# The middle of a ViT block: ternary scales, gated rows, value blocks and the scan reordered

**Trace summary.** One profiled execution on the slowest core, in us unless ns is written; L12 is line 12 of the kernel. 1 busy time (PEld: TensorE's weight loads), 2 busy tenths in 40 slices (PEclk: granted clock), 3 DMA queues, 4 the chain that ended last, 5 costly groups with the idle time before them and its releaser, 6 DMA issues.

```text
span 112.6 us, 2775 instructions
## 1 busy us (share of the span) xinstructions
PE 87.4 (78%) x1092; PEld 74.3 (66%) x1092; DVE 67.9 (60%) x190; ACT 45.8 (41%) x103; POOL 58.2 (52%) x87
## 2 busy tenths in 40 slices
PE   4988998779899995687629912999999999954600
PEld 2448897667696584567328801998999999943400
DVE  5257853673737789364484507947954766996540
ACT  0294800422523653461700023589563892263300
POOL 7003275030699007999999992029862290552210
PEclk9999999999999999999996799599999999999555
DMA  3999998899982100120000000000000000002011
GB/s 86 377 319 304 228 250 96 88 163 378 293 258 62 24 6 6 38 55 9 0 0 0 0 3 0 0 0 6 0 6 0 0 0 3 0 5 79 15 44 49
DMA packets 9933, 9.15 MB, mean 81 GB/s; under 512 B 3648, under 2 KB 8896, under 8 KB 9920
## 3 DMA queue, kind: packets, MB, share of 16 engines
q1 hardware_dynamic: 8384, 7.52, 26.8%
q10 hardware_dynamic: 1536, 1.44, 4.4%
HBM read 7.91 MB, written 0.52 MB: 75 GB/s over the span
## 4 chain that ended last, share of the span: by engine, by line
PE 35%; POOL 23%; DVE 12%; SPq 12%; issue 6%; DMA 4%; ACT 3%; POOLq 1%; DVEq 0%
PE bank L348 28%; POOL w_lo L1297 5%; POOL w_lo L1338 4%; POOL ternary_space L1331 4%; DMA wg_row<-in_L_attn_Wg_dram 4%; SPq L298 4%; PE bank L340 3%; POOL x L1384 3%; POOL hb_space L1387 3%; DVE early L1129 2%; PE bank L450 2%; SPq L294 2%; SPq L301 2%; POOL rstd L1302 1%; SPq L302 1%
## 5 line engine op out<-in xcount | busy, mean ns | idle before, releaser
L348 PE MATMUL bank<-early_r 128*128 128x256 f32 x88 | 12.8, 295 | 1.2 <-DVE early_r L921 0.7
L348 PEld LDWEIGHTS bank<-early_r 128*128 128x128 f32 x88 | 11.4, 197 | 1.8 <-DVE early_r L921 1.0
L348 PE MATMUL bank<-proj_in,early 128*128 128x256 f32 x32 | 9.6, 455 | 3.2 <-DVE early L1022 3.2
L340 PE MATMUL bank<-cst,early 128*128 128x128 f32 x44 | 7.5, 288 | 5.3 <-DVE early L1129 3.9
L854 ACT ACTIVATE ff_space<-bank,b1c 128x256 f32<-128x256 f32 x16 | 8.1, 506 | 6.4 <-PE bank L348 6.4
L1307 POOL TENSOR_TENSOR rstd<-var,neg_half 128x1 f32<-128x1 f32 x7 | 3.9, 553 | 12.7 <-DVE var L1164 12.7
L340 PEld LDWEIGHTS bank<-cst,early 128*128 128x128 f32 x44 | 5.1, 146 | 7.5 <-DVE early L1129 4.3
L348 PEld LDWEIGHTS bank<-proj_in,early 128*128 128x128 f32 x32 | 6.9, 226 | 4.8 <-issue 3.4
L450 PEld LDWEIGHTS bank<-AT,early 128*32 128x32 f32 x240 | 4.3, 109 | 6.8 <-ACT early L775 3.6
L450 PE MATMUL bank<-AT,early 128*32 128x64 f32 x240 | 6.4, 224 | 2.7 <-ACT early L775 2.7
L775 ACT ACTIVATE early<-turned_rows 128x64 f32<-128x64 f32 x16 | 4.1, 256 | 10.6 <-DVE turned_rows L958 10.4
(11 more groups left out here) (141 smaller groups left out, 243.4 us busy)
## 6 DMA issues: line engine op xcount, KB each, us to landing
ff_space<-in_L_attn_W_dram SPq DMA_DIRECT2D x2, 1024.0 KB, 9.4
early<-in_x_dram SPq DMA_DIRECT2D x3, 512.0 KB, 7.1
early<-in_L_tok_W_dram ACTq DMA_DIRECT2D x3, 256.0 KB, 3.3
x<-in_L_tok_pos_emb_dram ACTq DMA_DIRECT2D x4, 128.0 KB, 8.9
out_dram<-early SPq DMA_DIRECT2D x4, 128.0 KB
cst<-in_consts_dram SPq DMA_DIRECT2D x1, 456.0 KB, 5.0
a_in<-in_L_attn_A_dram SPq DMA_DIRECT2D x1, 256.0 KB, 9.7
proj_in<-in_L_attn_Wb_dram SPq DMA_DIRECT2D x1, 256.0 KB, 10.9
```

Of the source, the lines that this page charges most:

```text
L340: return nc.tensor.transpose(dst, src, ident if identity is None else identity)
L348: ins = nc.tensor.matmul(dst, lhs[i][a], rhs[i][b], start=first and n == 0, stop=last and n == len(passes) - 1, skip_group_check=check)
```

**Timings so far.**

| | us |
|---|---|
| median of 3 runs | 114.76 |
| lowest and highest | 113.72, 115.32 |
| the profiled execution: time | 114.38 |
| the profiled execution: span | 112.6 |
| granted TensorE clock, mean | 0.932 |
| busy: PE, DVE, POOL, ACT | 87.4, 67.9, 58.2, 45.8 |

**Task.**

```python
h = patches(x) @ tok_W.T + tok_b + pos_emb              # (B, T, D)
scores = h @ Wg + bg; m = top_k(scores, T // 4)         # mask
xn = layernorm(h, ln1_w, ln1_b)
attn = softmax(q @ k.T / 4) @ v @ Wo                    # 16 heads of 16, k and v shared
for t in range(T): s = tanh(s @ A.T + xn[t] @ Wb); y[t] = s @ Wc + Dp * xn[t]
x2 = h + (attn + y) * m + h * skip_gate * (1 - m)
xn2 = layernorm(x2, ln2_w, ln2_b)
r = layernorm(h + x2 + gelu(xn2 @ W1 + b1) @ W2 + b2)
xq = quantise_rows(r @ Hadamard, 4 bits)
wq = ternary(ffn_weight) * mean(abs(ffn_weight), axis=1)
out = layernorm(r + xq @ wq.T)
```

**Patch.** Nothing of the computation is changed; order, engines and buffers are.

- SyncE asks for the gate inputs (`bg_col`, `sg_col`, `wg_row`) ahead of the norm weights, and places the values in `v_blocks`, a view of the new tensor `late_r`, without waiting for the scores.
- VectorE makes the ternary scales after `turn(4)`; the softmax maximum and shift of one half stand together between two turns; residuals 0 and 1 stand before the last turns; the low part of the ternary weights stands after `turn(14)`.
- TensorE takes scores one step earlier, and the ternary transposes in the scan, into bank 3; `mix_states(1)` and `mix_states(2)` go later.
- ScalarE makes the gated rows and takes the gelu function once early; W2's high parts and the Hadamard copy go later.
- GpSimd loses the gated rows and takes the power ahead of the last pair of W2 low parts.

```diff
+        table = sb("table", [P, 1])
-        xn_hi_space = sb("xn_hi_space", [P, C * R], F32R)
-        xn_lo_space = sb("xn_lo_space", [P, C * R], F32R)
-        (xn2_hi,), (xn2_lo,) = carve(xn_hi_space, (2, C, D)), carve(xn_lo_space, (2, C, D))
+        late_r = sb("late_r", [P, 4 * C * R], F32R)
+        xn2_hi, xn2_lo, h2T_hi, h2T_lo = carve(late_r, (2, C, D), (2, C, D), (NT, C, P), (NT, C, P))
+        v_blocks = late_r[:].bitcast(F32).rearrange("p (h n) -> p h n", h=HPC)
...
 # SyncE
+            sp.dma_start(bg_col[:], bg.partition_broadcast(P)).then_inc(ld_gates, 16)
+            sp.dma_start(sg_col[:], skip_gate.partition_broadcast(P)).then_inc(ld_gates, 16)
+            sp.dma_start(wg_row[:], Wg.rearrange("d a -> (d a)").partition_broadcast(P)).then_inc(ld_gates, 16)
             for dst, src in ((ln1w, ln1_w), (ln1b, ln1_b), (ln2w, ln2_w), (ln2b, ln2_b)):
...
-            sp.dma_start(bg_col[:], ...); sg_col; wg_row
...
-            sp.wait_ge(s_done, 2)
             sp.wait_ge(vsd_ready, 1)
...
-                sp.dma_start(blocks[rows, e], v_sd[rows].rearrange("p n d -> p (n d)")).then_inc(v_placed, 16)
+                sp.dma_start(v_blocks[rows, e], v_sd[rows].rearrange("p n d -> p (n d)")).then_inc(v_placed, 16)
 # TensorE
             mix_states(0)
             scan_step(8)
+            scores(0)
+            scan_step(9)
+            scores(1)
+            scan_step(10)
             mix_states(1)
-            scan_step(9)
-            scores(0)
-            scan_step(10)
-            scores(1)
             scan_step(11)
             probs_to_keys(0)
             scan_step(12)
-            mix_states(2)
+            ternary_transposes()
             probs_to_keys(1)
...
             heads_to_features(1)
+            mix_states(2)
             mix_heads(0)
...
             mix_heads(3)
-            pe.wait_ge(tern_ready, 1)
-            pe.wait_ge(x2_ready, 2)
-            (the same four transposes, into bank[4])
 # ScalarE
+            def gated_rows(t):
+                act.wait_ge(mask_ready, 1)
+                nc.scalar.activation(hc[:, t], h[:, t], ACT.Copy, scale=c_rows[:, t:t + 1]).then_inc(hc_ready, 1)
             tanh_step(9)
             down_weights_hi(0)
             exp_half(0)
             tanh_step(10)
+            gated_rows(0)
+            gated_rows(1)
             exp_half(1)
             tanh_step(11)
             copy_after(pT_done, 1, pT[:, 0:512], bank[6][:, :], pT_ready)
+            gated_rows(2)
             tanh_step(12)
-            down_weights_hi(2)
+            gated_rows(3)
             copy_after(pT_done, 2, pT[:, 512:1024], bank[7][:, :], pT_ready)
             tanh_step(13)
+            copy_after(tern_T, 1, ternT_hi[:].rearrange("p k n -> p (k n)"), bank[3][:, :], ternT_hi_s)
+            tanh_step(14)
+            down_weights_hi(2)
             down_weights_hi(4)
-            tanh_step(14)
-            down_weights_hi(6)
             tanh_step(15)
-            act.wait_ge(ld_cst, 16)
-            nc.scalar.copy(had[:].rearrange("p k n -> p (k n)"), hadamard).then_inc(had_ready, 1)
             heads(0)
-            copy_after(tern_T, 1, ternT_hi[:].rearrange("p k n -> p (k n)"), bank[4][:, :], ternT_hi_s)
+            nc.scalar.activation(table[:, :], neg_half[:, 0:1], ACT.Gelu)
+            down_weights_hi(6)
+            act.wait_ge(ld_cst, 16)
+            nc.scalar.copy(had[:].rearrange("p k n -> p (k n)"), hadamard).then_inc(had_ready, 1)
 # VectorE
             turn(4)
+            ternary_scales()
...
-            turn(9)
             after(n)
             nc.vector.tensor_scalar(c_rows[:, :], m_rows[:, :], gate[:, 0:1], gate[:, 1:2],
                                     ALU.mult, ALU.add).then_inc(mask_ready, 1)
-            ternary_scales()
-            n = shift_max(0)
+            turn(9)
+            shift(0, shift_max(0))
             turn(10)
-            shift(0, n)
-            n = shift_max(1)
+            shift(1, shift_max(1))
             turn(11)
-            shift(1, n)
+            n_sum0 = sums(0)
             turn(12)
-            n_sum0 = sums(0)
-            turn(13)
             n_sum1 = sums(1)
-            scale_heads(0, n_sum0)
-            turn(14)
-            scale_heads(1, n_sum1)
-            turn(15)
             residual(0)
+            turn(13)
             residual(1)
+            scale_heads(0, n_sum0)
+            turn(14)
+            dve.wait_ge(ternT_hi_s, 1)
+            lo_part(ternT_lo[:]..., bank[3][:, :], ternT_hi[:]...).then_inc(ternT_split, 1)
+            scale_heads(1, n_sum1)
+            turn(15)
             heads(1)
             residual(2)
...
             split_norm2(0)
-            dve.wait_ge(ternT_hi_s, 1)
-            lo_part(ternT_lo[:]..., bank[4][:, :], ternT_hi[:]...).then_inc(ternT_split, 1)
             add_mixed(1)
 # GpSimd
             pool.wait_ge(mask_ready, 1)
-            for t in range(NT):
-                nc.gpsimd.tensor_scalar(hc[:, t], h[:, t], c_rows[:, t:t + 1], None, ALU.mult).then_inc(hc_ready, 1)
             pool.wait_ge(vsd_done, 1)
             for t in range(NT):
                 n_hb2 = step(nc.gpsimd.tensor_tensor(hb2[:, t], h[:, t], b2_row[:, :], ALU.add))
-            for j in range(0, FJ, 2):
+            for j in range(0, FJ - 2, 2):
                 weights_down_lo(j)
             inverse_root(0, 2, var2, 1, rstd2)
+            weights_down_lo(FJ - 2)
             after(n_hb2)
```

More of the change, by code:

```diff
@@ L180, in vit_block @@
         (prob,), (head_rows,), (quant,) = [carve(prob_space, shape) for shape in ((2, 32, T), (2, 512), (NT, D))]
-        o_hi_space = sb("o_hi_space", [P, C * R], F32R)
-        o_lo_space = sb("o_lo_space", [P, C * R], F32R)
-        (h2T_hi,), (h2T_lo,) = carve(o_hi_space, (NT, C, P)), carve(o_lo_space, (NT, C, P))
         stats = sb("stats", [P, NT, 6])
@@ L302, in _ @@
             sp.dma_start(cst[:, P:], consts[:, P:]).then_inc(ld_cst, 16)
-            sp.dma_start(bg_col[:], bg.partition_broadcast(P)).then_inc(ld_gates, 16)
-            sp.dma_start(sg_col[:], skip_gate.partition_broadcast(P)).then_inc(ld_gates, 16)
-            sp.dma_start(wg_row[:], Wg.rearrange("d a -> (d a)").partition_broadcast(P)).then_inc(ld_gates, 16)
             for dst, src in ((dp_row, Dp), (l1w_row, ln1_w), (l1b_row, ln1_b), (b2_row, b2)):
@@ L314, in _ @@
             sp.dma_start(w2_in[:], W2.rearrange("(a p) n -> p a n", p=P)).then_inc(ld_w2, 16)
-            sp.wait_ge(zeros_dve, 1)
-            sp.wait_ge(zeros_pool, 1)
+            sp.wait_ge(zeros_dve, 2)
+            sp.wait_ge(zeros_pool, 2)
             sp.wait_ge(k_rows_ready, 1)
@@ L539, in attend @@
                 pe.wait_ge(v_placed, 16 * HPC)
-                value_blocks = blocks[:].rearrange("p h (e t d) -> p h e t d", e=HPC, t=NT)
+                value_blocks = v_blocks.rearrange("p h (e t d) -> p h e t d", e=HPC, t=NT)
                 for b in range(16 * n, 16 * n + 16):
@@ L572, in mix_heads, with ternary_transposes @@
                     ins.then_inc(y_done, 1)
+            def ternary_transposes():
+                pe.wait_ge(tern_ready, 1)
+                for k in range(C):
+                    for a in range(C):
+                        ins = tr(bank[3][:, (2 * k + a) * P:(2 * k + a + 1) * P], tern[:, a, k * P:(k + 1) * P])
+                ins.then_inc(tern_T, 1)
             mix_states(0)
             scan_step(8)
+            scores(0)
+            scan_step(9)
+            scores(1)
+            scan_step(10)
             mix_states(1)
-            scan_step(9)
-            scores(0)
-            scan_step(10)
-            scores(1)
             scan_step(11)
@@ L624, in up @@
                         pe.wait_ge(w1_lo_ready, 8)
+                    if n == 3:
+                        pe.wait_ge(ternT_split, 1)
                     if n >= 4:
@@ L645, in down @@
                 elif t == 1:
-                    pe.wait_ge(ternT_split, 1)
+                    pe.wait_ge(x2_ready, 2)
                 elif t == 2:
@@ L923, in _ @@
             nc.vector.memset(warm[:], 1.0).then_inc(warm_ready, 1)
-            nc.vector.memset(blocks[:, 0:HPC // 2], 0.0).then_inc(zeros_dve, 1)
+            for half in range(2):
+                nc.vector.memset((blocks, v_blocks)[half][:, 0:HPC // 2], 0.0).then_inc(zeros_dve, 1)
             dve.wait_ge(ld_x[0], 16)
@@ L1107, in _ @@
             residual(0)
+            turn(13)
             residual(1)
+            scale_heads(0, n_sum0)
+            turn(14)
+            dve.wait_ge(ternT_hi_s, 1)
+            lo_part(ternT_lo[:].rearrange("p k n -> p (k n)"), bank[3][:, :],
+                    ternT_hi[:].rearrange("p k n -> p (k n)")).then_inc(ternT_split, 1)
+            scale_heads(1, n_sum1)
+            turn(15)
             heads(1)
@@ L1230, in _ @@
             split_norm2(0)
-            dve.wait_ge(ternT_hi_s, 1)
-            lo_part(ternT_lo[:].rearrange("p k n -> p (k n)"), bank[4][:, :],
```

(4 more changed lines are left out.)

**Forecast.** Bound by GpSimd's queue, with scan, heads, mixing and variance setting the end once changed. Gains of 1.0, 2.3 and 1.9 make 8.6 less at the normalised rows; 0.4 off leaves 8.2 less: 106.6 us, range 103.8 to 109.4.

**Effect.** The edit saved 8.4% of the run time.

| | before | after |
|---|---|---|
| median of 4 runs, us | 115.04 | 105.09 |
| lowest and highest | 113.72, 115.32 | 104.45, 105.98 |
| profiled execution: time, span | 114.38, 112.6 | 105.01, 103.2 |
| granted TensorE clock, mean | 0.932 | 0.944 |

The ratio is 0.9161, 95% interval 0.9061 to 0.9261: 9.7 us less by the ratio, where 8.2 was forecast. The time lies in the range.

What follows compares the result with a forecast made beforehand.

Steps and rivals of the forecast that it cites:

- Step 1: GpSimd's queue ahead of the power: ternary work starts 6.35 earlier and gated rows leave, 10.0 together, power done by 57.6.
- Step 2: GpSimd's queue: the gated rows leave it, priced as 3.63 us of queue length.
- Step 3: Front: the gate row landed 1.72 after VectorE was free; asking for it earlier gives about 1.0 us.
- Step 4: Scan: no 1.19 wait for value blocks, ternary scales (some 1.1) moved: 2.3 us; 0.4 off for work between last turns.
- Step 5: Scan's end: VectorE copied the heads only at 57.29, behind residuals waiting for gated rows; 1.9 us of that goes.
- The step behind the norm: From the norm to the end: order unchanged and dense on TensorE, so the gain reaches the end, 8.2 us less.
- The slower side: Gated rows, ternary copy and late W2 high parts on ScalarE delay last tanh steps, GpSimd's low parts over 10 us; 0.02.

**Why the prediction was right, and where its sum was off.**

**Cause.** The kernel took 9.7 us less (ratio 0.9161) because GpSimd's queue no longer set the start of the second norm, and the path it had hidden (scan, heads, mixing, variance) was made shorter as well. Neither is enough: GpSimd's side alone (early scales, gated rows on ScalarE, power ahead of the last weights) gave 0.9537; the scan's side alone (early gate loads, values in their own region, scores and softmax reordered) gave 1.0202, slower than before; the whole change gave 0.9161, 4.3 us below GpSimd's side alone. Two residual rows ahead of the last turns and the ternary transposes within the scan stand in neither half and were not tried alone. The prediction named the two paths and their order, and its 8.2 less was 1.5 short.

**Step 1: the queue ends last before; its idle 6.35 and the gated rows' 3.63 go, and it is then ahead of the variance.** Right. The ternary work started at 35.59 in place of 43.05 (1.1 of that is the front's), and GpSimd then stood idle for 2.23 ahead of the power. Before, this row began 3.36 behind the variance (GpSimd, 10 to 70 us):

```profile
66.86 0.71 POOL L1302 TENSOR_TENSOR rstd<-var,neg_half 128x2 f32<-128x2 f32 x1
```

**Step 2: what the gated rows were worth.** The prediction priced them as 3.63 of queue length. With the scales moved alone GpSimd was already done at 60.55, 7.84 before the power started, and the kernel gained nothing (115.53 us, ratio 1.0021). With the gated rows still ahead of it, GpSimd's run of two-input additions and subtractions lasted until 60.55, over VectorE's residual rows, and one such row took 6.32 in place of some 0.5; the heads copy behind it came at 61.14, and TensorE, idle for 7.15, ran the mixing at a clock of 0.50. With GpSimd told to wait ahead of its W2 low parts until the residual rows were done, the same kernel gave 0.9677. With no such wait, but the gated rows on ScalarE and the last pair of W2 low parts behind the power, GpSimd's run ended at 55.68 and the kernel gave 0.9537. So a good part of GpSimd's side was worth what it was because it ended GpSimd's run before VectorE's rows, and the prediction had no term for that. Its total did not suffer, since it took the moves together; but that no row was held in the changed kernel was luck as far as its argument goes, for two of them were issued at 52.59 into a run that lasted until 54.97, and passed in 1.79. The same hold explains the scan's side alone: there a residual row took 8.35, and with GpSimd waiting for it the kernel took 116.23 us (1.0081), so even unheld the shorter scan gave nothing under the old queue.

**Step 3: the front, 1.0.** Right in the trace: from the start of the variance to the first normalised rows 2.23 became 1.11. With only the gate loads put back late it was 2.17, and the kernel took 1.3 us more by the ratios (0.9270); that trace also received its first tile 1.5 later, so how much of the front's gain reaches the end is not settled.

**Step 4: the scan, 2.3, and 0.4 off for the work between the last turns.** The last turn moved from 54.43 to 50.86, 3.57, of which the front is 1.1; 2.5 is left for the scan. That is near the forecast, but it is made up otherwise. VectorE's turn(9), turn(12), turn(13) and turn(14), before (28 to 77 us) and then turn(9), turn(12) and turn(13) after:

```profile
41.46 0.25 DVE L958 STREAM_TRANSPOSE turned_rows<-bank 128x64 f32<-128x64 f32 x1
...
47.81 0.25 DVE L958 STREAM_TRANSPOSE turned_rows<-bank 128x64 f32<-128x64 f32 x1 [1.36 <-PE bank L450]
...
49.93 0.25 DVE L958 STREAM_TRANSPOSE turned_rows<-bank 128x64 f32<-128x64 f32 x1 [0.91 <-PE bank L450]
...
53.06 0.24 DVE L958 STREAM_TRANSPOSE turned_rows<-bank 128x64 f32<-128x64 f32 x1
```

```profile
41.73 0.24 DVE L969 STREAM_TRANSPOSE turned_rows<-bank 128x64 f32<-128x64 f32 x1
...
46.09 0.25 DVE L969 STREAM_TRANSPOSE turned_rows<-bank 128x64 f32<-128x64 f32 x1 [0.26 <-PE bank L447]
...
47.74 0.25 DVE L969 STREAM_TRANSPOSE turned_rows<-bank 128x64 f32<-128x64 f32 x1
```

From turn(9) to turn(12), where the scales had stood and the softmax was reordered, 6.35 became 4.36, 2.0 less, where 1.1 was priced, for the scales alone. Most of it is the softmax's order, which the prediction gave no price: before, ScalarE's exponentials waited for the shift that VectorE made only after the turn, and the tanh stood behind them, so it started 1.15 after turn(10) had ended and 1.15 after turn(11); with the shift ahead of the turn it is 0.41 and 0.42. ScalarE before, 28 to 79 us:

```profile
44.30 0.63 ACT L784 ACTIVATE early<-early 128x512 f32<-128x512 f32 x1 [1.79 <-DVE early L1003]
44.84 0.24 ACT L775 ACTIVATE early<-turned_rows 128x64 f32<-128x64 f32 x1
```

From turn(12) to turn(13) it is 0.5 less, and from turn(13) to turn(14) 1.4 less, where TensorE had idled 1.19 for the value blocks. Against these 3.8 stands a loss of 1.4 ahead of turn(9), for which the prediction had no term: turn(9) came at 41.73, 0.27 later than before, although turn(8) was 1.1 earlier. The mask copies had become slower (0.73 to 1.21), beside a GpSimd that was idle there before, and the gate row (0.25 to 0.88) now stood ahead of turn(9). That the scan's gain came out near 2.3 is in part luck: a gain and a loss that the prediction had not seen came near to each other. The 0.4 did not show: turn(14) to turn(15), with the ternary low part now between them, took 1.38 where it took 1.37.

**Step 5: the heads, 1.9.** Right: the heads copy moved from 57.29 to 51.69, 5.60, which is 2.0 more than the last turn.

**Step 6, which was missing: the mixing and the moments.** From the heads copy's end to the variance's end 5.2 became 4.4 (58.30 to 63.50; 52.74 to 57.12). Part of it, 0.26, is the variance instruction itself, 0.43 before and 0.17 after. The rest is the mixing: from its first matmul to the addition behind it 2.63 became 2.07. TensorE had a clock of 0.74 in this stretch before (58.4 to 61.1), half of its time at the lower level, and 1.00 after (52.8 to 55.0): it had idled 3.2 ahead of it before, and 0.4 now. The Trainium skill ("TensorE: Matmul & The Clock Gate", "What's actually happening") has the clock gated by how busy the engine has been, and the trace agrees in direction.

```profile
58.40:61.10 2.70, 2.65 (x9) 2.29 (x10) 1.09 (x3) 0.00 (x0) 2.70 (x5) 0.74 0.00 0
```

```profile
52.80:55.00 2.20, 2.11 (x10) 1.91 (x11) 1.62 (x3) 2.06 (x4) 2.16 (x3) 1.00 0.00 0
```

These are the stretches before and after: length, busy time of PE, PEld, DVE, ACT and POOL, the granted clock, and the DMA share and GB/s.

**The sum.** 1.1, 2.5, 2.0 and 0.8 bring the variance from 63.50 to 57.12; the power behind it started at once (57.19), where it had waited 3.36. Together 9.67 at the norm. The shortfall of the prediction was the 0.8 of step 6, the 0.4 taken off, and small change.

**The step behind the norm: same order, same length.** Right: 45.0 us from the normalised rows to the end before, 45.3 after. The up products of the feed-forward ran at a low clock in both, 0.54 and 0.51. The early gelu call could bring nothing: before, ScalarE's table load (1.28, at 70.52) ended 1.80 before TensorE had products for it.

**The slower side**, ScalarE's new rows holding tanh back, did not come. The rows took 0.45 to 0.51 each and lay between the tanh steps. What held the scan was VectorE: TensorE waited 1.22 for the tanh behind turn(9), because the mask copies and the gate row stand ahead of it (before, a like wait of 1.23 stood a step later, for the tanh behind turn(10)).

**What to carry to other kernels.**

When a queue ends last, find the path just under it and price the change at the later of the two; shorten both or the second gain stays hidden. In a run of GpSimd instructions with two SBUF inputs, look for VectorE instructions with two SBUF inputs that fall into it: one of them can last as long as the rest of the run (6.32 and 8.35 us here). With the scales early, a wait that breaks GpSimd's run turned no gain into 3.7 us, though all it does to GpSimd is to delay it; moving 3.6 us of GpSimd's work to ScalarE and 1.4 us behind the power instead, so that the run ends first, turned it into 5.3.

**What the runs showed of the hardware.**

**One VectorE instruction held for 6 and 8 us.** A `scalar_tensor_tensor` of 128x256 with two SBUF tensors took 0.39 to 0.95 in most places, 6.32 and 8.35 in two. Each of the two was issued about 0.15 after a GpSimd `tensor_tensor` had begun, and ended 0.3 after the whole run of such instructions behind it had (12 in the second case). The Trainium skill ("SBUF — State Buffer", "Who interferes with whom") says that a VectorE instruction with two SBUF inputs contends with a GpSimd instruction that reads SBUF; by the page's "Summary: rules for kernel authors" the second one to issue blocks until the first finishes. The traces agree that such a pair can block; on the length they do not, for the hold outlasted eleven ends of GpSimd instructions, and the measurement decides. VectorE instructions that read one input from PSUM (scaling the heads) took 0.69 beside GpSimd's two-input work in every trace.

It is not the rule everywhere. In the kernel before, the fourth residual row was issued 0.12 after GpSimd's hb2 additions had begun, the first of twelve two-input instructions in a row, and took 0.93; it ended at 59.47, when GpSimd had begun only its second addition, and the four additions were stretched to 3.00 from the 2.77 and 2.81 of other traces (VectorE, 58.7 to 60 us, and GpSimd, 10 to 70 us):

```profile
58.54 0.93 DVE L1104 SCALAR_TENSOR_TENSOR xhat<-xhat,m_rows,x 128x256 f32<-128x256 f32 x1
```

```profile
58.42 3.00 POOL L1387 TENSOR_TENSOR hb_space<-h,b_row 128x256 f32<-128x256 f32 x4
```

With the scan's side alone a row issued 0.15 after the beginning of the same additions took 8.35, so the moment of issue alone does not decide it. In the changed kernel, two residual rows issued at 52.59 into a run of W2 low parts took 1.79 together, and GpSimd's six parts took 4.53 against 4.20 in the kernel with GpSimd's side alone. What decides between a short wait and a hold for the whole run stays open.

**Small VectorE instructions beside a busy GpSimd.** These two rows are VectorE's timeline after, 38 to 42.2 us, while GpSimd made the ternary weights; before, GpSimd was idle there and the same four mask copies took 0.73 and the gate row 0.25.

```profile
39.44 1.21 DVE L1089 COPY m_rows<-m_bt 32x4 f32<-32x4 f32 x4
...
40.93 0.88 DVE L1094 TENSOR_SCALAR c_rows<-m_rows,gate 128x4 f32<-128x4 f32 x1
```

**The low clock wanders.** With the scales moved alone the mixing ran at 0.50 and the up products at 1.00, and from the normalised rows to the end it took 43.8 in place of 45.0. With only the gate loads put back the up products ran at 1.00 too, where the changed kernel, with the same order there, had 0.51. Differences of about 1 us between two traces can be this alone.
